# A graph layer with edge gathers: early gather indices by direct loads, edge lists in pieces of 96 rows, and set-up work moved between engines

## The edit

1. A small table `early` is filled by six direct loads straight from `src` and `dst`, one edge index to a partition: the indices of the first two units (8 tiles, 4 at each end). They are issued by ScalarE's queue ahead of the weights. The gathers of the first two units take their indices from it; only the third unit waits for `src_i` and `dst_i`.
2. Each edge list is loaded as pieces of 96 rows and 1 row and the short last row, instead of 97 rows and the short one; the shifted copies of `dst` come before the first loads of x, not after.
3. `ring_a` and `ring_b` are zeroed by ScalarE (a copy of `iota_w` with scale 0), not by VectorE. `ring_a`'s stands inside step 0 of ScalarE's loop.
4. The bias of the second layer, the centring of its weights, and the flags move from the set-up (or step 0) into step 1 on VectorE; the sum of the flags goes into the node bank `YN` ahead of the first node products, and no longer stands in front of the first sums.
5. The matmul that opens unit 0's products comes after the transposes of unit 0, and waits for its own bias alone. `prev_raw` and `next_raw` are filled with -1 by VectorE, not GpSimd.

```diff
+        EARLY = min(2, U // 2)
+        early_tiles = {}
+        for j in range(2 * EARLY):
+            early_tiles[j] = (0, j)
+            early_tiles[T - 2 * EARLY + j] = (1, j)
+        first_top = P * (T - 2 * EARLY)
+        full, rest = (E - first_top) // P, (E - first_top) % P
...
+            def load_full(t, to, a, at, count, i):
+                even = count // 16 * 16
+                for lo, hi in ((0, even), (even, count)):
+                    if lo < hi:
+                        sp.dma_start(t[to + lo:to + hi, :], a[at + lo * UR:at + hi * UR].rearrange("(r e) -> r e", e=UR)).then_inc(idx_loaded[i], 16)
             def load_rows(t, a, i):
-                sp.dma_start(t[0:U - 1, :], a[0:E - REST].rearrange("(r e) -> r e", e=UR)).then_inc(idx_loaded[i], 16)
+                load_full(t, 0, a, 0, U - 1, i)
                 sp.dma_start(t[U - 1:U, 0:REST], a[E - REST:E].rearrange("(r e) -> r e", r=1)).then_inc(idx_loaded[i], 16)
             sp.wait_ge(pads, 1)
             load_rows(dst_raw, dst, 0)
-            sp.wait_ge(pads, 3)
+            sp.wait_ge(pads, 2)
             load_rows(src_raw, src, 1)
-            load_rows(w_raw, edge_w, 2)
...
             ahead = 3
+            sp.wait_ge(pads, 3)
+            load_rows(w_raw, edge_w, 2)
+            sp.wait_ge(blanks, 2)
+            load_full(prev_raw, 1, dst, 0, U - 1, 3)
+            load_full(next_raw, 0, dst, UR, U - 2, 3)
+            sp.dma_start(next_raw[U - 2:U - 1, 0:REST], dst[E - REST:E].rearrange("(r e) -> r e", r=1)).then_inc(idx_loaded[3], 16)
             for n in range(CNT):
                 if plan.x_at[n] < plan.first + ahead:
                     load(n)
-            sp.wait_ge(blanks, 2)
-            sp.dma_start(prev_raw[1:U, :], dst[0:E - REST].rearrange("(r e) -> r e", e=UR)).then_inc(idx_loaded[3], 16)
...
-            nc.gpsimd.memset(prev_raw[:, :], -1).then_inc(blanks, 1)
-            nc.gpsimd.memset(next_raw[:, :], -1).then_inc(blanks, 1)
...
-            pool.wait_ge(src_tabled, 1)
-            pool.wait_ge(dst_tabled, 1)
+            pool.wait_ge(early_loaded, 32 * (1 + (full > 0) + (rest > 0)))
             for k in range(U):
                 for u, t in enumerate(plan.order[k]):
                     c = UT * k + u
                     s = c % (ROWS * UT)
+                    if k == EARLY and u == 0:
+                        pool.wait_ge(src_tabled, 1)
+                        pool.wait_ge(dst_tabled, 1)
                     if k >= ROWS:
                         pool.wait_ge(turned_d, c - ROWS * UT + 1)
                     for j, idx in ((0, src_i), (1, dst_i)):
+                        if k < EARLY:
+                            side, i = early_tiles[t]
+                            from_rows = early[:, j, side, i:i + 1]
+                        else:
+                            from_rows = idx[:, t:t + 1]
                         nc.gpsimd.indirect_dma_start(
-                            rows[:, s, j, :], None, x, bass.IndirectOffsetOnAxis(ap=idx[:, t:t + 1], axis=0)
+                            rows[:, s, j, :], None, x, bass.IndirectOffsetOnAxis(ap=from_rows, axis=0)
                         ).then_inc(gathered[s], 16)
...
                 if k == 0:
                     pe.wait_ge(cnt_tabled, 1)
                     pe.wait_ge(rel_made, 1)
-                    pe.wait_ge(redo_ready, 1)
...
                 if n == 0:
                     pe.wait_ge(centred, 2)
                     pe.wait_ge(bias_made, 2)
+                    pe.wait_ge(flags_made, 1)
+                    nc.tensor.matmul(YN[0:1, 0:8], ones_c[:, :], bad[:, :], start=True, stop=True).then_inc(flags_summed, 1)
+                    pe.wait_ge(redo_ready, 1)
...
+                if 0 < i < U:
+                    open_products(i)
                 if 0 <= i < U:
-                    open_products(i)
                     sources(i)
                 if i - 2 in plan.x_of:
                     node_logits(plan.x_of[i - 2])
                 if 0 <= i < U:
                     targets(i)
-                if i == 1:
-                    pe.wait_ge(flags_made, 1)
-                    pe.wait_ge(rel_made, 1)
-                    nc.tensor.matmul(M1[0:1, 0:8], ones_c[:, :], bad[:, :], start=True, stop=True).then_inc(flags_summed, 1)
+                if i == 0:
+                    open_products(i)
...
+            act.wait_ge(early_blank, 1)
+            for q, a in enumerate((src, dst)):
+                act.dma_start(early[:, q, 0, 0:2 * EARLY], a[0:2 * EARLY * P].rearrange("(u p) -> p u", p=P),
+                              allow_slow_non_contiguous=True).then_inc(early_loaded, 16)
+                if full:
+                    act.dma_start(early[:, q, 1, 0:full], a[first_top:first_top + full * P].rearrange("(u p) -> p u", p=P),
+                              allow_slow_non_contiguous=True).then_inc(early_loaded, 16)
+                if rest:
+                    act.dma_start(early[0:rest, q, 1, full:full + 1], a[E - rest:E].rearrange("(p u) -> p u", u=1)).then_inc(early_loaded, 16)
             act.dma_start(msg_raw[:, :, :], msg_w.rearrange("(a p) n -> p a n", p=P)).then_inc(weights_loaded, 16)
...
-            for q in range(2):
+
+            def place_bias(q):
                 act.wait_ge(parts_made, 3 * q + 3)
                 for j in range(3):
-                    act.dma_start(bias_s[j:j + 1, q, :], parts[:, q, j, :]).then_inc(parts_placed, 16)
-            for q in range(2):
-                act.wait_ge(parts_placed, 96)
+                    act.dma_start(bias_s[j:j + 1, q, :], parts[:, q, j, :]).then_inc(parts_placed[q], 16)
+
+            def spread_bias(q):
+                act.wait_ge(parts_placed[q], 48)
                 nc.scalar.activation(bias3[:, q, :, :], bias_s[:, q:q + 1, :].broadcast_to([3, UT, H]), ACT.Copy).then_inc(bias_made, 1)
+            place_bias(0)
+
+            def blank_ring(ring, made):
+                some = iota_w[:, 0:P].rearrange("p (a n) -> p a n", a=1).broadcast_to([P, (RING + TAIL) // P, P])
+                nc.scalar.activation(ring[:, :].rearrange("p (a n) -> p a n", n=P), some, ACT.Identity, scale=0.0).then_inc(made, 1)
+            act.wait_ge(consts, 6)
+            blank_ring(ring_b, cleared_b)
...
+                if i == 0:
+                    spread_bias(0)
...
                 if i == 0:
+                    blank_ring(ring_a, cleared_a)
+                if i == 0:
                     act.wait_ge(turned_cnt, 1)
...
+                if i == max(1, plan.at[0] - 2):
+                    place_bias(1)
+                if i == max(1, plan.at[0] - 1):
+                    spread_bias(1)
...
+            nc.vector.memset(early[:, :, :, :], 0).then_inc(early_blank, 1)
             nc.vector.memset(dst_raw[PAD0:U, REST:UR], N).then_inc(pads, 1)
...
+            nc.vector.memset(prev_raw[:, :], -1).then_inc(blanks, 1)
+            nc.vector.memset(next_raw[:, :], -1).then_inc(blanks, 1)
...
-            link(nc.vector.memset(ring_a[:, :], 0.0))
             dve.wait_ge(dst_kept, 1)
             nc.vector.tensor_scalar(dst_i[:, :], dst_t[:, :], float(N - 1), None, ALU.min).then_inc(dst_tabled, 1)
-            link(nc.vector.memset(ring_b[:, :], 0.0))
...
             split_bias(0)
-            split_bias(1)
             centre(0, msg_raw, msg_c)
...
-            centre(1, upd_raw, upd_c)
...
-                link(nc.vector.tensor_reduce(redo_f[:, 0:1], M1[0:1, 0:8], AX.X, ALU.add))
+                link(nc.vector.tensor_reduce(redo_f[:, 0:1], YN[0:1, 0:8], AX.X, ALU.add))
...
-                if i == 1:
-                    flag()
                 if 0 <= i - 1 < U:
                     if (i - 1) % RL == 0:
                         load_places(i - 1)
+                    if i == 1:
+                        dve.wait_ge(cleared_a, 1)
+                        dve.wait_ge(cleared_b, 1)
...
-                if i == 0:
+                if i == 1:
+                    split_bias(1)
+                    centre(1, upd_raw, upd_c)
                     flags()
+                if here == 0:
+                    flag()
```

More of the change, by code:

```diff
@@ L168, in build @@
         cross = sb("cross", [U, 2])
+        early = sb("early", [P, 2, 2, UT], I32)
         src_i = sb("src_i", [P, T], I32)
@@ L225, in build @@
         M = (M0, M1)
+        early_blank = sem("early_blank")
+        early_loaded = sem("early_loaded")
         pads = sem("pads")
         blanks = sem("blanks")
+        cleared_a = sem("cleared_a")
+        cleared_b = sem("cleared_b")
         consts = sem("consts")
@@ L248, in build @@
         parts_made = sem("parts_made")
-        parts_placed = sem("parts_placed")
+        parts_placed = [sem(f"parts_placed{i}") for i in range(2)]
         bias_made = sem("bias_made")
@@ L368, in node_rows, with parts_of @@
             return a[NODES[n][2]:NODES[n][2] + UR, :].rearrange("(c p) n -> p c n", p=P)
+        EARLY = min(2, U // 2)
[5 more added lines that the diff above has]
```

(19 more changed lines are left out.)

## The program it belongs to

```python
em = jnp.concatenate([x[src], x[dst]], axis=-1)
em = jax.nn.relu(layer_norm(em @ msg_w + msg_b, msg_g, msg_beta)) * edge_weights[:, None]
msgs = jax.ops.segment_sum(em, dst, num_segments=num_nodes)
counts = jax.ops.segment_sum(jnp.ones((src.shape[0], 1), x.dtype), dst, num_segments=num_nodes)
messages = msgs / (counts + 1e-08) * (counts > 0)
gate = jax.nn.sigmoid(x @ gate_w + gate_b)
h_new = jax.nn.relu(layer_norm(jnp.concatenate([x, messages], axis=-1) @ upd_w + upd_b, upd_g, upd_beta))
out = _layernorm(x + gate * h_new + (1.0 - gate) * x)
```

## Baseline

| what | us |
| --- | --- |
| time, median of 3 runs | 1118.49 (1112.05 to 1118.56) |
| time of the profiled execution | 1112.86 |
| its span | 1111.0 |
| TensorE busy | 949.1 (85%) |
| VectorE busy | 876.2 (79%) |
| ScalarE busy | 876.2 (79%) |
| GpSimd busy | 763.8 (69%) |
| mean granted TensorE clock | 0.91 |

### One profiled run, no edit

One profiled execution on the slowest core, in us unless ns is written; L12 is line 12 of the kernel. 1 busy time (PEld: TensorE's weight loads), 2 busy tenths in 40 slices (PEclk: granted clock), 3 DMA queues, 4 the chain that ended last, 5 costly groups with the idle time before them and its releaser, 6 DMA issues.

```text
span 1111.0 us, 22271 instructions
## 1 busy us (share of the span) xinstructions
PE 949.1 (85%) x6230; PEld 813.1 (73%) x6230; DVE 876.2 (79%) x3423; ACT 876.2 (79%) x3579; POOL 763.8 (69%) x798
## 2 busy tenths in 40 slices
PE   1678999989988999999898898988989899899662
PEld 1566787778877788778787787877778787788562
DVE  4744898987987969898698887988879879788742
ACT  1134799987987879898798888988888889798765
POOL 2777777777777777777777777777777777777000
PEclk9978999988989979999899898998999989899866
DMA  2711243333334334433344344333434433333101
GB/s 68 181 51 50 68 110 101 110 109 90 97 103 119 92 90 108 110 110 100 100 108 110 89 109 111 107 97 103 110 93 108 110 104 104 101 91 84 32 29 36
DMA packets 130659, 105.72 MB, mean 95 GB/s; under 512 B 16298, under 2 KB 117504, under 8 KB 130532
## 3 DMA queue, kind: packets, MB, share of 16 engines
q0 software_dynamic: 25088, 51.43, 18.0%
q1 hardware_dynamic: 103840, 52.30, 16.4%
q10 hardware_dynamic: 1604, 0.53, 0.2%
HBM read 78.59 MB, written 25.60 MB: 94 GB/s over the span
## 4 chain that ended last, share of the span: by engine, by line
POOL 38%; issue 13%; PE 10%; DMA 4%; DVE 3%; ACT 3%; DVEq 0%; ACTq 0%
POOL rows L470 38%; DMA rows<-in_x_dram,dst_i 4%; PE psum L591 2%; PE psum L526 2%; PE psum L562 2%; PE psum L575 1%; DVE hg L1012 1%; PE psum L500 1%; PE psum L510 1%; ACT junk L735 1%; DVE yg L1041 1%; PE psum L541 1%; ACT junk L751 0%; PE psum L572 0%; PE psum L542 0%
## 5 line engine op out<-in xcount | busy, mean ns | idle before, releaser
L470 POOL DMA_INDIRECT rows<-in_x_dram,src_i x392 | 378.8, 966 | 144.0 <-issue 110.9
L470 POOL DMA_INDIRECT rows<-in_x_dram,dst_i x392 | 380.5, 971 | 119.5 <-issue 119.5
L526 PE MATMUL psum<-msg_c,xT 128*128 128x128 f32 x1568 | 237.8, 315 | 12.8 <-ACT xT L699 7.8
L526 PEld LDWEIGHTS psum<-msg_c,xT 128*128 128x128 f32 x1568 | 224.1, 227 | 24.4 <-issue 14.3
L706 ACT ACTIVATE junk<-psum 128x128 f32<-128x128 f32 x392 | 102.9, 277 | 79.1 <-PE psum L526 75.6
L751 ACT ACTIVATE junk<-yg,y_neg 128x128 f32<-128x128 f32 x392 | 152.9, 408 | 15.1 <-DVE y_neg L1048 14.7
L763 ACT ACTIVATE og<-yg,y_off,y_rstd 128x128 f32<-128x128 f32 x392 | 160.6, 483 | 1.2 <-DVE y_off L1062 1.0
L973 DVE TENSOR_TENSOR ring_a<-psum,ring_a 128x344 f32 (+45 forms) x196 | 89.9, 458 | 78.8 <-PE psum L542 60.0
L541 PE MATMUL psum<-pick,em 128*128 128x372 f32 (+45 forms) x392 | 142.2, 447 | 10.8 <-issue 6.1
L1041 DVE SCALAR_TENSOR_TENSOR yg<-hg,gate_n,xg 128x128 f32<-128x128 f32 x392 | 114.7, 349 | 20.1 <-ACT hg L744 19.8
L952 DVE TENSOR_SCALAR pick<-iota_w,rel,wq 128x380 f32<-128x380 f32 (+55 forms) x392 | 130.1, 397 | 0.3
(11 more groups left out here) (139 smaller groups left out, 1711.6 us busy)
## 6 DMA issues: line engine op xcount, KB each, us to landing
xg<-in_x_dram SPq DMA_DIRECT2D x98, 256.0 KB, 4.0
out_dram<-og SPq DMA_DIRECT2D x97, 256.0 KB
rows<-in_x_dram,src_i POOLq DMA_INDIRECT x392, 2.5
rows<-in_x_dram,dst_i POOLq DMA_INDIRECT x392, 2.5
dst_raw<-in_dst_dram SPq DMA_DIRECT2D x1, 194.0 KB
src_raw<-in_src_dram SPq DMA_DIRECT2D x1, 194.0 KB
w_raw<-in_edge_weight_dram SPq DMA_DIRECT2D x1, 194.0 KB
prev_raw<-in_dst_dram SPq DMA_DIRECT2D x1, 194.0 KB
```

Of the source, the lines that this page charges most:

```text
L470: nc.gpsimd.indirect_dma_start(rows[:, s, j, :], None, x, bass.IndirectOffsetOnAxis(ap=idx[:, t:t + 1], axis=0)).then_inc(gathered[s], 16)
L526: last = nc.tensor.matmul(Y[:, u * P:(u + 1) * P], xT[:, k % 2, j, u * P:(u + 1) * P], msg_c[:, j, :], start=False, stop=u == UT - 1 and j ...
```

## On the chip

The kernel now needs 0.85% less time.

| | before | after |
| --- | --- | --- |
| time, median (10 runs each) | 1117.36 us (1112.05 to 1122.0) | 1106.88 us (1104.49 to 1111.43) |
| ratio, with its 95% interval | | 0.9915 (0.989 to 0.9939) |
| span of the profiled execution | 1111.0 us | 1103.3 us |
| TensorE, VectorE, ScalarE, GpSimd busy | 85, 79, 79, 69% | 86, 78, 80, 69% |
| first gather, last gather start | 25.1, 1027.1 us | 7.1, 1020.4 us |

A forecast was written before the change was run, and what follows sets the result against it. GpSimd's stream of gathers was taken to set the loop's end, with an untouched 84 us tail. Minus 16 us for its earlier start and plus 2 of new waits made minus 14: from 1118.5 to 1104 us, range 1093 to 1116.

The forecast's parts named there:

- the sum: Whole kernel: minus 16 us for the start of the gathers, plus 2 of new waits, so minus 14 us.
- main term: Start of GpSimd's gathers: 15 to 17 us earlier with direct indices, entered as minus 16 us.
- the stream's earlier start: First gather on GpSimd: at about 8 to 10 us instead of 25.1, which is 15 to 17 us earlier.
- the faster lists: Set-up loads of the edge lists: they come some 8 us sooner, on the way to unit 0's transposed targets.
- what counts is how much earlier the stream of gathers starts: GpSimd's gathers set the loop's end; the gain is their earlier start, less what they wait more for later.
- The step on unit 0's transposes: Unit 0's targets, needed transposed after 24 gathers at about 39 us, come at 37 to 40 instead of 52.4.
- The clears taken off VectorE: Set-up on VectorE: it loses two clears of 3.79 us with their links, helping unit 0's targets be transposed sooner.
- The term for new waits: Units 1 and 2: ScalarE's other clear and VectorE's moved centring and flags cost 1 to 3 us; 2 in total.
- The way to the other side: First five units: TensorE, held by ScalarE's clears and late second bias, never catches up; about 1124 us; slower had chance 0.05.

## Review

### Why the prediction was half right

The time, 1106.88 us, lies in the forecast range of 1093 to 1116 and near the 1104 that was given as likeliest. The kernel got faster by 0.85%; the sum had given 14 us, some 10.5 were measured; over 1% had been given a chance of 0.64, and within 1%, where it came, 0.31. The mechanism behind the number was wrong in its main term, and it is partly luck that the number came out near: the gain credited to the stream's earlier start came from the list loads, and a cost that was not priced, the flags, took part of it back.

**Why the kernel got faster: the list loads.** Put alone into the kernel before, loading the edge lists as pieces of 96 rows and 1 row instead of 97 rows took it to 1101.74 us, a ratio of 0.9867 (0.9834 to 0.99), against 0.9915 (0.989 to 0.9939) for the whole change; that is at least the whole gain. In the kernel before, these lines by stretch (the stretch in us, its length, busy time of TensorE's matmuls, its weight loads, VectorE, ScalarE and GpSimd, clock, DMA share, GB/s) show what the loads cost:

```profile
4.00:12.00 8.00, 0.00 (x0) 0.00 (x0) 1.76 (x3) 1.28 (x1) 1.32 (x3) 1.00 0.21 63
12.50:20.30 7.80, 2.00 (x8) 1.78 (x8) 4.22 (x2) 0.00 (x0) 0.00 (x0) 1.00 0.07 25
```

In the second, while one list of 97 rows is loaded and little else, 0.07 of the sixteen DMA engines' time is used, about one engine (1/16 is 0.0625), at 25 GB/s. After the change, from 3 to 13 us, the share is 0.93 at 236 GB/s, with loads of x beside the lists. The Trainium skill, page "DMA: Bandwidth & Descriptors", section "Why a DMA increments its semaphore by 16 and not by 1", says that a copy is split over the largest number of engines up to 16 that divides the slowest dimension (of more than one element) of both sides. By that rule it is 16 engines for 96 rows, and 1 for the prime 97. The trace agrees, by its share of 0.07. The prediction named the faster lists as one term of several, worth some 8 us on the way to unit 0's transposes; alone they brought them 11.8 us sooner, at 40.57 instead of 52.37.

**The step "what counts is how much earlier the stream of gathers starts" failed.** The earlier start was put at 15 to 17 us and was 18.0 (7.1 against 25.1), so its size was right and its worth was not. With the gathers of the changed kernel held back to 15.5 us by waiting for the tables, it took 1108.02 us, a ratio of 0.9923 against 0.9915: 8.4 us of start were worth nothing that can be measured. A few us could hide in the intervals, but at unit 10 the stream was only 0.4 us behind the changed kernel's (125.2 against 124.8). And with the direct index loads alone put into the kernel before the ratio was 1.0024. The ring holds three units, so from the fourth unit on a gather needs a buffer that TensorE frees. In the first steps TensorE's way through the set-up counts, and the stream's start only changes how long it waits: its idle time put down to TensorE was 23.6 us in the changed kernel and 14.9 with the gathers held back.

**The step on unit 0's transposes held.** They were put at 37 to 40 us and came at 36.91, from 52.37. Of its terms, the lists gave 11.8 us and everything else together 3.7. The clears taken off VectorE gave nothing up to 22.87 us, where TensorE's product over `base` starts in both the changed kernel and the one with the pieces alone (22.86).

**The term for new waits was too small.** It was 1 to 3 us for units 1 and 2, and 2 in the sum; the stream's waits for buffers grew by 10.3 us, from 13.3 to 23.6. Of the 13.3, which the prediction took for waiting, some 8 were the ordinary gaps of 0.3 us. The stream's lead over the kernel before went from 18.3 us at unit 3 to 15.0 at unit 4, where it met TensorE's pace; to 13.9 at unit 6; to 9.6 at unit 8 and 7.7 at unit 9; and was 6.7 at the last gather.

**The cause of the largest new wait was missed: the flags.** The prediction didn't price the place where VectorE reads their sum. In the kernel before it was read in step 1, and TensorE waited 0.51 us for it. Moved behind the picks of step 4, and in the bank of the first node products, it holds TensorE idle for 4.57 us; the granted clock is 0.50 for about 6 us after it, and the stream waits 5.58 us for a buffer. With the sum taken a step sooner and nothing else changed, the kernel took 1100.05 us (0.985, 0.9819 to 0.988) against 1106.88 (0.9915): the reading in step 4 costs about 0.65%, some 7 us. Adding the move to the kernel with the 96-row pieces alone took that from 1101.74 to 1105.55 us; those intervals overlap, but a stall of 4.48 us is in the trace, and unit 10 starts 2.7 us later.

**What it feared came by half.** The way to the other side had TensorE held by ScalarE's clears and the late second bias, the early start all given back, and TensorE never catching up, about 1124 us. The 8.4 us of start that were tried were given back. But TensorE does catch up when the gathered rows are there: with a gather ring of four units instead of three the changed kernel took 1096.23 us (0.9811, 0.9776 to 0.9845). The ring of three is what turns a slow first step into lost time. That the clears, the second bias, the centring and the new order of the loads cost or bring little is only inferred, as none of them was tried by itself: the 96-row pieces with the moved flags stood at 0.9907 and the whole change at 0.9915.

So the measured gain is, in ratios: 1.3% from the lists, less about 0.4 to 0.65% for the flags, and nothing measurable from the rest.

### What to carry to other kernels

When a producer with a bounded ring starts sooner, ask which engine frees its buffers, and how much sooner that one moves; here 8.4 us of start beyond that were given back as waits. Before pricing moved small work, see what it shares: here a small result in a bank that the next products need made TensorE wait 4.57 us for the place in VectorE's order where it was read. And look at the DMA share in the stretch of a load beside its row count: here 0.07 while a list of 97 rows was in flight, about one of sixteen engines, and splitting off one row was worth 1.3%.

### What the runs showed of the hardware

- While a load of 97 rows of 2 KB ran, the DMA share was 0.07 at 25 GB/s, and the next issue on the same queue took 9.37 us; in pieces of 96 rows and 1 row two issues took 0.63 us together.
- The six small index loads (4 bytes per element) landed in 2.4 to 3.3 us beside lists in 96-row pieces, and the first gather started at 7.1 us. Beside lists of 97 rows five of them landed in 2.2 to 2.6 us and the last in 9.3, and the first gather started at 13.2. What held the last one stays open.
- A stall of 4.6 us on TensorE, which was at a granted clock of 1.00 before it, was followed by about 6 us at 0.50; eight products took 2.08 us there and 1.16 at 1.00. The stall isn't the only way to the low clock: without it, with the flags summed a step sooner, the clock was 0.53 from 84.5 to 88 us.
- Between two executions the same gathers took 674.7 and 681.2 us, with gaps of 212.1 and 212.3 us: what one execution loses to another can lie in the gathers' own durations, with no wait to show it.
